# Second attention: copying turned outputs on ScalarE, inverting and multiplying on GpSimd

**Profiler page.** How to read it: one execution, slowest core, us unless ns; L and a number is a source line. 1 busy time by engine, 2 the same in 40 slices (tenths; PEclk the granted TensorE clock), 3 DMA queues, 4 the chain that set the end, 5 groups by cost and what they waited for, 6 DMA issues and landing times. The chain is left out here.

```text
span 557.0 us, 15382 instructions
## 1 busy us (share of the span) xinstructions
PE 496.7 (89%) x5609; PEld 320.4 (58%) x5610; DVE 481.1 (86%) x1158; ACT 398.8 (72%) x863; POOL 335.7 (60%) x407
## 2 busy tenths in 40 slices
PE   3998999999999997998886999999989999999523
PEld 1556888888888876988772455555423333334203
DVE  4798999999999997858976999998888999997687
ACT  4898999999999995456443555555548888887843
POOL 2696888888888888556742788788644111113111
PEclk9999999999999999999997999999959999999775
DMA  9100000000113110000015300000000000000002
GB/s 218 51 3 1 8 7 8 3 14 8 41 41 86 33 46 17 2 0 2 2 18 59 40 5 19 18 17 18 15 6 14 12 6 3 2 4 1 0 0 76
DMA packets 13839, 12.85 MB, mean 23 GB/s; under 512 B 5115, under 2 KB 11270, under 8 KB 13670
## 3 DMA queue, kind: packets, MB, share of 16 engines
q1 hardware_dynamic: 13766, 11.88, 9.3%
HBM read 7.55 MB, written 1.05 MB: 15 GB/s over the span
## 5 line engine op out<-in xcount | busy, mean ns | idle before, releaser
L517 POOL TENSOR_TENSOR p_lo<-p,p_hi 128x512 f16<-128x512 f32 x123 | 142.2, 1157 | 24.8 <-ACT p L419 21.0
L1586 ACT ACTIVATE arena_v<-wide 128x512 f32<-128x512 f32 x128 | 76.3, 599 | 16.2 <-PE wide L1406 14.0
L1779 DVE TENSOR_REDUCE neg_max<-wide 128x2 f32<-128x512 f32 x128 | 84.2, 684 | 2.9 <-PE wide L1386 1.4
L417 ACT ACTIVATE p_hi<-wide 128x512 f16<-128x512 f32 x128 | 76.5, 598 | 11.2 <-PE wide L350 7.6
L534 DVE TENSOR_REDUCE neg_max<-wide 128x4 f16<-128x1024 f32 x64 | 78.3, 1224 | 4.6 <-PE wide L328 0.3
L1540 ACT ACTIVATE arena_v<-wide 128x256 f32<-128x256 f32 x128 | 49.0, 384 | 44.8 <-PE wide L1318 25.3
L419 ACT ACTIVATE p<-wide 128x512 f32<-128x512 f32 x128 | 77.1, 602 | 0.0
L1711 DVE SCALAR_TENSOR_TENSOR arena_o<-arena_v,gate,wide 128x256 f32<-128x256 f32 x128 | 58.5, 477 | 11.5 <-ACT arena_v L1540 9.2
L369 PE MATMUL wide<-arena_v,p_hi 128*128 128x65 f16 x512 | 54.6, 195 | 3.3 <-POOL p_lo L517 3.3
L373 PE MATMUL wide<-arena_v,p_lo 128*128 128x65 f16 x512 | 54.5, 194 | 0.0
L371 PE MATMUL wide<-arena_v,p_hi 128*128 128x64 f16 x512 | 54.4, 193 | 0.0
(11 more groups left out here) (317 smaller groups left out, 1375.2 us busy)
## 6 DMA issues: line engine op xcount, KB each, us to landing
shift_rows<-neg_max_t SPq DMA_DIRECT2D x128, 0.5 KB
arena_v<-in_f_w SPq DMA_DIRECT2D x8, 256.0 KB, 2.9
arena_o<-ctx_halves SPq DMA_DIRECT2D x12, 128.0 KB
arena_v<-arena_o SPq DMA_DIRECT2D x96, 16.0 KB
out<-xres SPq DMA_DIRECT2D x4, 256.0 KB, 2.2
arena_o<-in_ctx_t SPq DMA_DIRECT2D x1, 768.0 KB, 5.8
xres<-in_x SPq DMA_DIRECT2D x1, 768.0 KB, 10.2
arena_v<-in_ctx_tok SPq DMA_DIRECT2D x4, 192.0 KB, 2.6
```

What stands on the lines that cost most here:

```text
L417: nc.scalar.activation(p_hi[:, s % RING, cols], score_bank[s % 2][:, cols], ACT.Exp, scale=SCALE0)
L517: nc.gpsimd.tensor_tensor(p_lo[:, s % RING, cols], p32[:, s % 2, cols], p_hi[:, s % RING, cols], ALU.subtract).then_inc(lo_ready, 1)
L1586: nc.scalar.activation(p1[:, s % RING1, :], score_bank[s % 2][:, :], ACT.Exp, scale=SCALE1).then_inc(p1_ready, 1)
L1779: nc.vector.tensor_reduce(neg_max1[:, g, QT * j:QT * j + QT], max_home(s)[:, :].rearrange("p (q k) -> p q k", q=QT), AX.X, ALU.max, negate ...
```

**Old kernel.**

- median of 3 runs: 559.31 us
- profiled execution, its span: 558.7 us, 557.0 us
- busy over the span: TensorE, VectorE, ScalarE, GpSimd: 89%, 86%, 72%, 60%
- busy in 460 to 470 us: TensorE, VectorE, ScalarE, GpSimd: 10.00, 9.67, 8.41, 1.50 us
- granted TensorE clock in 420 to 510 us: 1.00
- x32: inversion L1787, product L1790, addition L2022 (mean): 199, 225, 320 ns
- x128: maxima L1779, exponentials L1586 (mean): 684, 599 ns
- x32: copy of 128x256 L1595, copy of 8x128 L1580 (mean): 378, 250 ns
- starts of the last seven additions L2022: 500.52, 502.57, 505.87, 508.26, 510.99, 513.14, 514.82 us

**Task.**

```python
xn = _layernorm(x, ln_g, ln_b)
xfn = _layernorm(xf, tln_g, tln_b)
q = (xn @ q_w + q_b).reshape(B, T, H, dh)
k = (xfn @ k_w + k_b).reshape(B, N, H, dh)
v = (xfn @ v_w + v_b).reshape(B, N, H, dh)
att = jnp.einsum('bthd,bnhd->btnh', q, k) / np.float32(np.sqrt(dh))
w = jax.nn.softmax(att, axis=2)
y = jnp.einsum('btnh,bnhd->bthd', w, v).reshape(B, T, D)
...
x = x + y      # then layer norm of x, and the largest |value| of all of it
```

**Change tried.** ScalarE copies the turned outputs and sums out of PSUM into a new buffer of two groups. GpSimd inverts the sums by a power of minus one, multiplies, and then adds as before. VectorE's `finish` is gone. The step numbers at which the work is issued stay.

```diff
--- before.py
+++ after.py
@@ -1214,6 +1214,8 @@
         st3, norm3, rs3, z3_ready, x_topped = (sem(n) for n in ("st3", "norm3", "rs3", "z3_ready", "x_topped"))
         y_inv = sb1("y_inv", [P, 2, QT, 4])
         y_norm = sb1("y_norm", [P, 2, QT, 4, DH1])
+        minus_one = sb1("minus_one", [P, QT, 4])
+        y_sums = sb1("y_sums", [P, 2, QT, 4, DH1 + 1])
         score_bank, max_bank, y_bank, shift_bank, yt_bank = banks[0:2], banks[2:4], banks[4:6], banks[6], banks[7]
         LEAD_MAX, LEAD_SHIFT, LAG_PV, LAG_Y, LAG_YT, LAG_FINISH = 14, 8, 5, 8, 10, 11
         LAG_Z3 = LAG_FINISH + 5
@@ -1230,8 +1232,8 @@
         max1_done, max1_read, shift1_done, shift1_read, scores1_done, p1_ready, staged, pv1_done = (
             sem(n) for n in ("max1_done", "max1_read", "shift1_done", "shift1_read", "scores1_done", "p1_ready",
                              "staged", "pv1_done"))
-        y1_read, y1t_done, y1_inverted, y1t_read, x3_ready = (
-            sem(n) for n in ("y1_read", "y1t_done", "y1_inverted", "y1t_read", "x3_ready"))
+        y1_read, y1t_done, y1_scaled, y1t_read, x3_ready = (
+            sem(n) for n in ("y1_read", "y1t_done", "y1_scaled", "y1t_read", "x3_ready"))
         shift1_row = [sem("shift1_row_even"), sem("shift1_row_odd")]
 
         def there(b, s):
@@ -1594,6 +1596,13 @@
                         wait(act, y1t_done, group(b, u) - 1)
                         nc.scalar.activation(y_sb[:, (u // 4) % 2, :], y_bank[(u // 4) % 2][:, 0:S],
                                              ACT.Copy).then_inc(y1_read, 1)
+                    u = s - LAG_FINISH
+                    if u % 4 == 0 and there(b, u):
+                        y = yt_bank[:, 0:QT * P].rearrange("p (q j r) -> p q j r", q=QT, j=4)
+                        act.wait_ge(y1t_done, b * GT + (u // 4 + 1))
+                        wait(act, y1_scaled, 2 * group(b, u) - 1)
+                        nc.scalar.activation(y_sums[:, (u // 4) % 2, :, :, :], y[:, :, :, 0:DH1 + 1],
+                                             ACT.Copy).then_inc(y1t_read, 1)
                     if s - 1 in WEIGHTS_AT:
                         weights_out(WEIGHTS_AT.index(s - 1))
                     if s == CLIPS_AT + 8:
@@ -1780,23 +1789,9 @@
                                             max_home(s)[:, :].rearrange("p (q k) -> p q k", q=QT),
                                             AX.X, ALU.max, negate=True).then_inc(max1_read, 1)
 
-                def finish(b, s):
-                    g = (s // 4) % 2
-                    y = yt_bank[:, 0:QT * P].rearrange("p (q j r) -> p q j r", q=QT, j=4)
-                    dve.wait_ge(y1t_done, b * GT + (s // 4 + 1))
-                    nc.vector.reciprocal(y_inv[:, g, :, :], y[:, :, :, DH1]).then_inc(y1_inverted, 1)
-                    dve.wait_ge(y1_inverted, b * GT + (s // 4 + 1))
-                    wait(dve, x3_ready, group(b, s) - 1)
-                    nc.vector.tensor_tensor(y_norm[:, g, :, :, :], y[:, :, :, 0:DH1],
-                                            y_inv[:, g, :, :].unsqueeze(3).to_broadcast([P, QT, 4, DH1]),
-                                            ALU.mult).then_inc(y1t_read, 1)
-
                 def step(b, s):
                     if there(b, s + LEAD_MAX):
                         max_of(b, s + LEAD_MAX)
-                    u = s - LAG_FINISH
-                    if u % 4 == 0 and there(b, u):
-                        finish(b, u)
                     u = s - LAG_FINISH - 1
                     if u % H1 == H1 - 4 and there(b, u):
                         dve.wait_ge(x3_ready, b * GT + (u // 4 + 1))
@@ -2012,12 +2007,23 @@
                         nc.gpsimd.tensor_copy(v_stage[:, :, h:h + 4, 0:DH1],
                                               v1[:, bass.ds((b + u // H1) * QT, QT), DH1 * h:DH1 * h + 4 * DH1]
                                               .rearrange("p t (h d) -> p t h d", h=4)).then_inc(staged, 1)
+                    if s == AFTER_TAIL:
+                        nc.gpsimd.memset(minus_one[:, :, :], -1.0).then_inc(y1_scaled, 1)
+                        pool.wait_ge(y1_scaled, 1)
                     if isinstance(b, int) and count(b, s) in (0, 4, 8):
                         on_grid(s // 4)
                     u = s - LAG_FINISH
                     if u % 4 == 0 and there(b, u):
                         h = u % H1
+                        y = y_sums[:, (u // 4) % 2, :, :, :]
                         pool.wait_ge(y1t_read, b * GT + (u // 4 + 1))
+                        nc.gpsimd.tensor_tensor(y_inv[:, (u // 4) % 2, :, :], y[:, :, :, DH1], minus_one[:, :, :],
+                                                ALU.pow).then_inc(y1_scaled, 1)
+                        pool.wait_ge(y1_scaled, 2 * group(b, u) + 2)
+                        nc.gpsimd.tensor_tensor(y_norm[:, (u // 4) % 2, :, :, :], y[:, :, :, 0:DH1],
+                                                y_inv[:, (u // 4) % 2, :, :].unsqueeze(3).to_broadcast([P, QT, 4, DH1]),
+                                                ALU.mult).then_inc(y1_scaled, 1)
+                        pool.wait_ge(y1_scaled, 2 * group(b, u) + 3)
                         rows = xres[:, bass.ds((b + u // H1) * QT, QT), DH1 * h:DH1 * h + 4 * DH1]
                         nc.gpsimd.tensor_tensor(rows, rows, y_norm[:, (u // 4) % 2, :, :, :]
                                                 .rearrange("p q j d -> p q (j d)"), ALU.add).then_inc(x3_ready, 1)
```

**Effect.** New time over old: 1.0348, so slower.

The changed kernel takes 579.24 us (579.14 to 580.41) against 559.27 us: a ratio of 1.0348, 95% interval 1.0333 to 1.0363. That is 20 us slower; the forecast was 572.0 us with a range of 565.5 to 578.0.

What follows compares the result with a forecast made beforehand. The prediction took TensorE to pace the steady part of the second attention, with VectorE close behind. It summed 559.3 + 9.6 (waits for statistics) + 3.5 (last groups) to about 572 us, range 565.5 to 578.0.

Steps and rivals of the forecast that it cites:

- TensorE paces the groups: Steady part of the second attention: the chain of waits holds only matmuls, and a group of four heads takes 3.0 us.
- VectorE's relief: VectorE loses a reciprocal and a product (0.20 and 0.22 us) in each of 32 groups; alone this returns under 1.5 us.
- ScalarE's copy costs nothing: ScalarE's added copy of 136 elements, about 0.27 us, falls behind an exponential where ScalarE idles 0.30 us; counted as nothing.
- The power takes 1.66 us for 8 columns: GpSimd's power in each group: about 1.66 us for 8 columns, from 1.01 us for 4 and 2.31 for 12.
- Six waits for statistics, 1.6 us each, 9.6 us in all: Every fourth group VectorE waits about 2.1 us for the residual, delaying the maximum matmul 1.6 us; six such groups, 9.6 us.
- The last groups add 3.5 us: Last seven groups: GpSimd needs 7 x 2.4 plus 3.0 us, about 20 against 15; with VectorE's relief, 3.5 us added.
- the subtraction of VectorE's relief: In the last seven groups, VectorE's lighter work was counted against GpSimd's about 20 us against 15, leaving 3.5 us.

**Why the prediction was wrong in size, and right in most of its mechanism.**

The forecast was 572.0 us (565.5 to 578.0), and the measured time is 579.24. The main cause of the 20 us is the duration of GpSimd's power of minus one on 128x8 values, 1652 ns. With that operation alone replaced by a product (207 ns; the sums are then not inverted) and every instruction and wait left in place, the kernel took 561.29 us against 560.1 us of the kernel before and 579.24 us of the change. The power shows in two places: VectorE and then TensorE wait for it at the statistics of six sequences, and GpSimd falls behind in the last groups. With the first six statistics taken three steps later and the last seven inversions back on VectorE, the kernel took 559.87 us.

- **What bounds the stage.** The forecast said that TensorE paces the groups and that VectorE's relief is worth under 1.5 us. Right: with both of these edits, and VectorE without its product everywhere and without 25 of 32 inversions, the ratio to the kernel before is 0.9997 (0.9983 to 1.0011), and in its trace the steady part is 0.9 us shorter, for which the later statistics may be the reason as well. VectorE's 9.7 busy of 10 us had looked like a bound, but TensorE had 10.00.
- **ScalarE's copy costs nothing.** Right to about 0.2%, which copy and longer way together cost when the power is made cheap (1.0021, 1.0008 to 1.0034). The copy was described wrongly as 136 elements. The heads have 8 features, so the copy has 2 x 4 x 9 = 72, and it took 225 ns where 270 was forecast. In the steady part it fell into idle time: the next exponential still waited 0.18 us for TensorE.
- **The power takes 1.66 us for 8 columns.** Right: 1.652, interpolated from 1.01 us for 4 columns and 2.31 for 12. The Trainium skill, GPSIMD Engine Reference, section 3.1, puts a two-input elementwise operation at about 2.6 cycles per element at 1.2 GHz; an estimate from it is 17 ns for 8 elements. The trace is in line with it for the product: from 207 ns for 128x8 to 297 ns for 128x64 it is 1.6 ns for each column, so that nearly all of the 207 ns is fixed cost. It is not for the power, with about 0.16 us for each column (0.58 us for 1, 2.31 for 12); the measurement decides.
- **Six waits for statistics, 1.6 us each, 9.6 us in all.** The mechanism was right: VectorE waited 1.63 us (2.1 had been worked out), the next maximum came late, and TensorE paused 1.52 us, with 1.65 us more between statistics (13.83 for 12.18). The size was the first thing that failed. Taking the first six statistics three steps later brought 2.35% back, about 13 us. Most of what is missing is TensorE's clock, which the sum did not have: behind the first and the sixth pause it ran about 3 us at a granted clock of about 0.50, and these two stretches cost about 1.4 and 1.5 us. With the statistics later, the clock stayed at 1.00; with the pauses kept and only the last inversions moved, both stretches were there again. About 0.9 us more came back because the statistics were then 12.03 us apart and not 12.18 as in the kernel before. The Trainium skill, TensorE: Matmul & The Clock Gate, Part 1, says that the array runs at either 1.2 or 2.4 GHz and falls to the lower when it has been idle. The trace agrees on the two levels; it shows the lower one behind two of six like pauses, and the higher one behind the other four.
- **The last groups add 3.5 us.** This term failed too: putting only the last seven inversions back on VectorE took off 1.05%, about 6 us. GpSimd's work had been added up well, as about 20 us against the 15 in which these groups end in the kernel before. The step that failed is the subtraction of VectorE's relief. The chain ran through GpSimd's powers there, and VectorE stood idle for 7.82 and 4.60 us, so lighter work on it could give nothing. Left out, besides, was that GpSimd works in order: it waited 1.08 us for VectorE to prepare the two-column power of the statistics, with the next group's sums already copied. The kernel before has the same wait, but there GpSimd has idle time to spare. The 5 us without the subtraction, and this 1.1, make up the 6.

The two terms as measured, about 13 and 6 us, make up 3.40 of the 3.48%; as predicted they made 13.1 us. Both errors lay on the same side, and so the time fell outside the range.

**What to carry to other kernels.**

Before work moves to another engine, compare not only its sum with the period (2.5 of 3.0 us fitted here) but its latency with the step at which the next in-order engine asks for the result. Here three steps of distance between a residual and its statistics were worth 13 us. Look as well at the end of the stage, where the groups come faster than the steady period and the new engine may have extra work of its own; there, what is taken off an engine that waits is worth nothing. Where TensorE will pause, leave room in the range for its clock.

**What the runs showed of the hardware that was not expected.**

- Pauses of TensorE that look alike do not cost alike. Of six pauses of about 1.5 us, all from the same cause, the first and the sixth were each followed by about 3 us at a granted clock of about 0.50, and the four between by none. The matmuls by the values (x8) took 1.07 us there instead of 0.64. Why these two and not the others stays open.
- On GpSimd the operation decides: a product of 128x8 took 207 ns and a power of the same operands 1652 ns, eight times as long. In the changed kernel a power took 583 ns for 1 column, 720 for 2, 1016 for 4, 1652 for 8 and 2280 for 12.
